# PNA's moments pass: squares in PSUM and scanned first, two banks for turning back, the next turn ahead of the group's turns back

### Which function is being tuned?

```python
m = jnp.concatenate([h[dst], h[src]], axis=-1) @ W_pre + b_pre
cnt = jax.ops.segment_sum(jnp.ones((m.shape[0],), m.dtype), dst, num_segments=n)
deg = jnp.maximum(cnt, 1.0)[:, None]
mean = jax.ops.segment_sum(m, dst, num_segments=n) / deg
mean_sq = jax.ops.segment_sum(m * m, dst, num_segments=n) / deg
std = jnp.sqrt(jax.nn.relu(mean_sq - mean * mean) + STD_EPS)
mn = jnp.where(has, jax.ops.segment_min(m, dst, num_segments=n), 0.0)
mx = jnp.where(has, jax.ops.segment_max(m, dst, num_segments=n), 0.0)
```

### What was edited?

The squares go to a PSUM tensor of one buffer instead of two SBUF buffers. The order of a group's parts becomes squares, sum, least, most. `BK` has two banks instead of three; the small product `UPTO` now lies in the first of them. TensorE turns group k+1 ahead of turning back group k, where it turned group k+2 behind it. ScalarE squares group k+1 after the first part of group k is copied. The waits for the buffers' last readers follow that order. The number and shapes of the operations stay as they were.

```diff
@@ -2060,7 +2060,9 @@
     name = "m_"
     Q = 4
     PARTS = 4
-    BANKS = 3
+    SUM, LEAST, MOST, SQUARES = range(PARTS)
+    TURNS = (SQUARES, SUM, LEAST, MOST)
+    BANKS = 2
     PAIRS = GROUP // 2
     with ExitStack() as ctx:
         def sb(n, shape, dt=F32):
@@ -2074,12 +2076,12 @@
         DOWN = sb("DOWN", [P, 2, SLOTS], BF16)
         XT = sb("XT", [P, 2, PARTS, SLOTS])
         XB = sb("XB", [P, 2, GROUP, PARTS, D])
-        SQT = fin.spare[:, 0:2 * SLOTS].rearrange("p (b c) -> p b c", b=2)
-        zero = fin.spare[:, 2 * SLOTS:2 * SLOTS + PARTS * D]
+        zero = fin.spare[:, 0:PARTS * D]
         big = sb("big", [P, 2])
         GT = ctx.enter_context(nc.psum_tensor(name + "GT", [P, 2, SLOTS], F32))
         BK = ctx.enter_context(nc.psum_tensor(name + "BK", [P, BANKS, 512], F32))
-        UPTO = ctx.enter_context(nc.psum_tensor(name + "UPTO", [P, 2, 3, TILES], F32))
+        SQT = ctx.enter_context(nc.psum_tensor(name + "SQT", [P, SLOTS], F32))
+        UPTO = BK[:, 0, 0:2 * 3 * TILES].rearrange("p (m c t) -> p m c t", m=2, c=3)
         whole = sb("whole", [P, TILES], I32)
         digits_i = sb("digits_i", [P, 3, TILES], I32)
         digits = sb("digits", [P, 3, TILES], BF16)
@@ -2109,8 +2111,8 @@
         def landings(k):
             return 16 * (min((k + 1) * GROUP, CHUNKS) - k * GROUP + k // Q * GROUP)
 
-        def halves(k, m):
-            return (PARTS * k + m) * 2
+        def halves(k, i):
+            return (PARTS * k + i) * 2
 
         with nc.Block() as block:
             @block.gpsimd
@@ -2160,20 +2162,21 @@
             def _(act):
                 def resets(k):
                     act.wait_ge(same_in[k % 4], 16 * (k // 4 + 1))
-                    wait(act, scanned, PARTS * (k - 2) + 3)
+                    wait(act, scanned, PARTS * (k - 1))
                     nc.scalar.activation(UP[:, k % 2], SAME[:, k % 4, :], ACT.Identity, bias=big[:, 0:1], scale=-BIG)
                     nc.scalar.activation(DOWN[:, k % 2], SAME[:, k % 4, :], ACT.Identity, bias=big[:, 1:2], scale=BIG).then_inc(reset_done, 1)
 
                 def squares(k):
                     act.wait_ge(gt_done, k + 1)
-                    wait(act, scanned, PARTS * (k - 1))
-                    nc.scalar.activation(SQT[:, k % 2], GT[:, k % 2], ACT.Square).then_inc(sq_done, 1)
-
-                def back(k, m):
+                    wait(act, scanned, PARTS * (k - 1) + 1)
+                    nc.scalar.activation(SQT[:], GT[:, k % 2], ACT.Square).then_inc(sq_done, 1)
+
+                def back(k, i):
+                    m = TURNS[i]
                     for h in range(2):
-                        n = halves(k, m) + h
+                        n = halves(k, i) + h
                         act.wait_ge(bk_done, n + 1)
-                        if m == 0 and k >= 2:
+                        if i == 0 and k >= 2:
                             for q in (2 * h, 2 * h + 1):
                                 act.wait_ge(stored[k % 2][q], 16 * (k // 2))
                         nc.scalar.copy(XB[:, k % 2, 4 * h:4 * h + 4, m, :], BK[:, n % BANKS, :].rearrange("p (s d) -> p s d", s=4)).then_inc(xb_done, 1)
@@ -2182,14 +2185,15 @@
                 resets(0)
                 resets(1)
                 squares(0)
-                squares(1)
                 act.wait_ge(chain, 1)
                 nc.scalar.activation(fin.s2, fin.rd, ACT.Ln, bias=g["ones"][:, 0:1]).then_inc(logs, 1)
                 for k in range(PICKS):
-                    for m in range(PARTS):
-                        back(k, m)
+                    back(k, 0)
+                    if k + 1 < PICKS:
+                        squares(k + 1)
+                    for i in range(1, PARTS):
+                        back(k, i)
                     if k + 2 < PICKS:
-                        squares(k + 2)
                         resets(k + 2)
                 nc.scalar.activation(sqrt_of[:], g["ones"][:, 0:1], ACT.Sqrt)
 
@@ -2233,13 +2237,14 @@
                     dve.wait_ge(same_in[k % 4], 16 * (k // 4 + 1))
                     dve.wait_ge(gt_done, k + 1)
                     dve.wait_ge(sq_done, k + 1)
-                    for m, (keep, rows, joined, op) in enumerate((
-                            (same, GT[:, c], ALU.mult, ALU.add), (UP[:, c], GT[:, c], ALU.add, ALU.min),
-                            (DOWN[:, c], GT[:, c], ALU.add, ALU.max), (same, SQT[:, c], ALU.mult, ALU.add))):
-                        if m == 1:
+                    scans = {SUM: (same, GT[:, c], ALU.mult, ALU.add), LEAST: (UP[:, c], GT[:, c], ALU.add, ALU.min),
+                             MOST: (DOWN[:, c], GT[:, c], ALU.add, ALU.max), SQUARES: (same, SQT[:], ALU.mult, ALU.add)}
+                    for i, m in enumerate(TURNS):
+                        keep, rows, joined, op = scans[m]
+                        if m == LEAST:
                             dve.wait_ge(reset_done, k + 1)
-                        wait(dve, scanned, PARTS * (k - 1) + m + 1)
-                        wait(dve, bk_done, halves(k - 2, m) + 2)
+                        wait(dve, scanned, PARTS * (k - 1) + i + 1)
+                        wait(dve, bk_done, halves(k - 2, i) + 2)
                         V.tensor_tensor_scan(out=XT[:, c, m, :], data0=keep, data1=rows,
                                              initial=XT[:, 1 - c, m, SLOTS - 1:SLOTS], op0=joined, op1=op).then_inc(scanned, 1)
                 dve.wait_ge(scanned, PARTS * PICKS)
@@ -2247,17 +2252,18 @@
             @block.tensor
             def _(pe):
                 def turn(k):
-                    wait(pe, scanned, PARTS * (k - 2) + 3)
+                    wait(pe, scanned, PARTS * (k - 1))
                     pe.wait_ge(gathered[k % Q], base[k % Q] + landings(k))
                     for s in range(GROUP):
                         ins = nc.tensor.transpose(GT[:, k % 2, s * P:(s + 1) * P], G[:, k % Q, s, :], g["eye"][:])
                     ins.then_inc(gt_done, 1)
 
-                def turn_back(k, m):
-
-                    pe.wait_ge(scanned, PARTS * k + m + 1)
+                def turn_back(k, i):
+
+                    m = TURNS[i]
+                    pe.wait_ge(scanned, PARTS * k + i + 1)
                     for h in range(2):
-                        n = halves(k, m) + h
+                        n = halves(k, i) + h
                         wait(pe, xb_done, n - BANKS + 1)
                         for s in range(4):
                             ins = nc.tensor.transpose(BK[:, n % BANKS, s * P:(s + 1) * P],
@@ -2266,17 +2272,16 @@
 
                 pe.wait_ge(start, 4)
                 turn(0)
-                turn(1)
                 pe.wait_ge(indexed, 3)
                 for m, rows in enumerate((not_later, all_ones)):
                     ins = nc.tensor.matmul(UPTO[:, m].rearrange("p c t -> p (c t)"), rows[:], digits[:].rearrange("p c t -> p (c t)"),
                                            start=True, stop=True)
                 ins.then_inc(ranked, 1)
                 for k in range(PICKS):
-                    for m in range(PARTS):
-                        turn_back(k, m)
-                    if k + 2 < PICKS:
-                        turn(k + 2)
+                    if k + 1 < PICKS:
+                        turn(k + 1)
+                    for i in range(PARTS):
+                        turn_back(k, i)
         sem.retire()
         for k in range(PICKS - Q, PICKS):
             g["rows_gathered"][k % Q] += landings(k)
```

### Where does the old version spend its time?

The page is one execution under the profiler, slowest core; times in us unless marked ns, Lnnn a source line. Parts: engine busy times, 40 slices in busy tenths (PEclk is TensorE's granted clock), DMA queues, the critical chain, the costliest instruction groups (busy, mean ns, idle before and its releaser), DMA issues. The chain is left out here.

```text
span 4753.5 us, 79156 instructions
## 1 busy us (share of the span) xinstructions
PE 3229.7 (68%) x19497; PEld 2761.8 (58%) x19497; DVE 3212.5 (68%) x7496; ACT 2330.0 (49%) x4887; POOL 3360.5 (71%) x3428
## 2 busy tenths in 40 slices
PE   4888888887433334436566656665597888888886
PEld 3666666666433333335455555555465777777776
DVE  5888888887533333345677778777656676667677
ACT  4776666664200000003566666666535566666665
POOL 4777777774777777776777777777523777777774
PEclk7555555556766656667777777777798788888887
DMA  7333333331222222222677777777732333333333
GB/s 141 87 88 88 87 87 88 88 88 36 64 55 55 55 56 55 55 56 66 200 250 254 252 247 256 250 260 250 257 111 65 79 83 81 81 80 82 82 82 75
DMA packets 368299, 567.20 MB, mean 119 GB/s; under 512 B 107028, under 2 KB 171191, under 8 KB 367860
## 3 DMA queue, kind: packets, MB, share of 16 engines
q1 hardware_dynamic: 254190, 332.06, 21.5%
q0 software_dynamic: 106720, 227.64, 20.0%
q10 hardware_dynamic: 6950, 2.44, 0.2%
HBM read 328.98 MB, written 230.89 MB: 118 GB/s over the span
## 5 line engine op out<-in xcount | busy, mean ns | idle before, releaser
L2121 POOL DMA_INDIRECT m_G<-dr_tab,chunk_src x782 | 878.9, 1124 | 247.1 <-issue 238.0
L896 POOL DMA_INDIRECT e_G<-dr_tab,src_idx x830 | 792.6, 955 | 272.4 <-issue 233.5
L896 POOL DMA_INDIRECT v_G<-dr_tab,src_idx x830 | 789.4, 951 | 253.4 <-issue 245.6
L1899 POOL DMA_INDIRECT s_G<-dr_tab,chunk_src x760 | 717.3, 944 | 235.5 <-issue 226.7
L2007 PE MATMUL s_OUT<-s_G,s_S 128*128 x1664 | 378.0, 419 | 557.9 <-POOLq L1892 511.3
L2007 PEld LDWEIGHTS s_OUT<-s_G,s_S 128*128 128x128 f32 x1664 | 353.0, 323 | 582.6 <-issue 582.6
L2263 PE MATMUL m_BK<-eye,m_XT 128*128 128x128 f32 x3136 | 544.4, 342 | 170.2 <-ACT m_XB L2179 160.7
L1953 DVE TENSOR_TENSOR ACC<-ACC,s_OUT 128x129 f32 x832 | 241.4, 290 | 591.5 <-PE s_OUT L2007 474.1
L2263 PEld LDWEIGHTS m_BK<-eye,m_XT 128*128 128x128 f32 x3136 | 487.8, 181 | 217.1 <-ACT m_XB L2179 187.7
L1329 PE MATMUL e_OUT<-e_RH,e_S 128*128 128x144 f32 x1664 | 512.6, 477 | 1.9 <-DVE e_RH L1215 1.9
L2456 ACT COPY f_AT<-r_TP 128x512 f32<-128x512 f32 (+1 forms) x13 | 7.2, 554 | 943.9 <-PE r_TP L2478 943.9
(11 more groups left out here) (377 smaller groups left out, 7226.4 us busy)
## 6 DMA issues: line engine op xcount, KB each, us to landing
dr_ends<-m_XB SPq DMA_DIRECT2D x392, 512.0 KB, 4.4
e_LR<-dr_row_loc SPq DMA_DIRECT2D x104, 256.0 KB
v_LR<-dr_row_loc SPq DMA_DIRECT2D x104, 256.0 KB
m_SAME<-dr_row_same SPq DMA_DIRECT2D x98, 256.0 KB, 5.7
s_G<-dr_tab SPq DMA_DIRECT2D x1408, 0.5 KB
s_G<-dr_tab ACTq DMA_DIRECT2D x1408, 0.5 KB
e_G<-dr_tab,src_idx POOLq DMA_INDIRECT x830
v_G<-dr_tab,src_idx POOLq DMA_INDIRECT x830
```

The costliest lines, as they stand in the source:

```text
L896: pool.indirect_dma_start(out=out, out_offset=None, in_=table, in_offset=bass.IndirectOffsetOnAxis(ap=g["src_idx"][:, step:step + 1], axis ...
L1899: pool.indirect_dma_start(out=G[:, c % (RING * GROUP), 0:D], out_offset=None, in_=table[:, :], in_offset=bass.IndirectOffsetOnAxis(ap=g["c ...
L2121: pool.indirect_dma_start(out=G[:, k % Q, c % GROUP, :], out_offset=None, in_=table[:, :], in_offset=bass.IndirectOffsetOnAxis(ap=g["chunk ...
```

### How fast was the old version?

| what | value |
|---|---|
| profiled execution's own time | 4755.44 us |
| span of its profile | 4753.5 us |
| GpSimd's gathers of this pass | 782 (762 of them between 2300.1 and 3391 us) |
| PE, PEld, DVE, ACT, POOL busy over the span | 68%, 58%, 68%, 49%, 71% |
| HBM traffic at 2500 to 3300 us | 253 GB/s |
| mean granted TensorE clock over the span | 0.706 |

### What was predicted before the run?

GpSimd was taken to bound the pass. From 4757.8 us, 98 x 1.3 = 127 us was subtracted (1.4 us a group lost, 0.1 allowed for waits), giving 4631 us, range 4608 to 4685.

### Did it help?

New time over old: 0.9713, so faster.

The changed kernel takes 4618.97 us (median of 4 runs, 4616.72 to 4628.26) against 4755.88 us for the kernel before in the same comparison. The ratio is 0.9713, 95% interval 0.9696 to 0.9730: 136.9 us less. The profiled execution was the longest of the four, 4628.26 us, with a span of 4626.2 us. It was already 7.5 us later when this pass began (first gather at 2282.5 us, before at 2275.0), so the pass is best measured from its own start.

The account below looks back on a forecast made before the run.

Parts of the forecast that it names:

- GpSimd bounds the pass: In this pass GpSimd's 782 gathers took 878.9 us, and all but 9 us of its 247.1 us idle is issue.
- The squares' scan shuts GpSimd out, because both its streams lie in SBUF: Scan of the squares: an overlapping gather took 2.17 us against 0.94; loss 141 us, 1.4 us of each group's 11.4.
- GpSimd's pace is then 8 x (0.94 + 0.30) = 9.95 us a group: Gathers of a group: with all four scans having a PSUM source, GpSimd should issue a group in 9.95 us.
- The others follow that pace: Other engines, per group: VectorE busy 9.0 us, ScalarE 7.2, TensorE 6.7, or 8.4 at its low pace.
- The traffic fits: DMA in this pass: would rise from 252 GB/s at share 0.76 to 289 at 0.87, expected to fit, though close.
- 0.1 us a group for waits with two banks: TensorE's short waits with two banks: 0.1 us a group allowed, though its group has over a microsecond spare.
- Turning and squaring the next group early keeps the scans fed with one buffer: Order of turns and squares: turning k+1 ahead and squaring it early keeps scans fed with a single squares buffer.
- The strongest way to the other side: TensorE, squares and ScalarE wait chained with two banks: 11.8 us a group, about 4795 us; chance of slower 0.05.

### Why was the prediction right, and where it was too careful?

The main cause: the scan of the squares read both of its streams from SBUF, and a gather that GpSimd started while it ran ended only 0.75 us after it, having taken 1.8 to 3.0 us instead of 0.94. GpSimd, whose gathers follow one another with 0.30 us between them, sets the pace of the pass. With the squares in PSUM the 782 gathers took 739.7 us instead of 878.9, 139.2 us less, and the kernel became 136.9 us faster, from 4755.9 to 4619.0 us. The forecast was 4631 us, 12 us too slow.

- *GpSimd bounds the pass.* Right. With the squares back in SBUF and a second scan that also read both streams from there, the mean gather was 1362 ns instead of the changed kernel's 946, and the kernel took 4942.6 us: the 325 us added to the gathers came out as 323.6 us of time. It was forecast at 4850 to 4910 us, because a second long gather was priced like the first and cost more.
- *The squares' scan shuts GpSimd out, because both its streams lie in SBUF.* This was assumed from one pair of rows, and the runs bear it out. With only the squares put back into SBUF the kernel took 4762.7 us and the mean gather was 1124 ns again. With ScalarE writing an equal copy to SBUF that no scan read, it took 4619.7 us at 944 ns, so the write is not the cause. Nor is it a 4-byte stream from SBUF as such: in another pass VectorE runs an operation of 1.2 us that reads one from SBUF and its other input from PSUM, and the 90 gathers that start during it take 0.94 to 0.95 us. The Trainium skill, in "SBUF — State Buffer", section "Who interferes with whom", says: "A DVE instruction with two SBUF inputs contends with a GpSimd instruction that reads SBUF". The trace agrees: from 2400 to 3200 us of the kernel before there are 70 such scans and 70 long gathers, each beside one. The same section infers that a `tensor_tensor` with both inputs in SBUF leaves the generation of DMA descriptors alone, because that needs the write interface. Here an indirect gather beside such a `tensor_tensor` took 1.39 us instead of 0.94; the gather also reads its row numbers from SBUF, and no run separates the two parts of its work.
- *GpSimd's pace is then 8 x (0.94 + 0.30) = 9.95 us a group.* With these rounded rows the product is 9.92; with the other pass's mean of 944 ns it is 9.95. Measured: 976.9 us from the first gather's start to the last's, / 781 x 8 = 10.0 us.
- *The others follow that pace.* Right: in 200 us of 20 groups VectorE was busy 180.4 us, 9.0 a group, ScalarE 7.3, TensorE 6.3. TensorE was cheaper than the 8.4 us that its slowest stretch before had given, at a granted clock of 0.85 against 0.78 before.
- *The traffic fits.* Forecast 289 GB/s at a share of 0.87, measured 289 at 0.86.
- *0.1 us a group for waits with two banks.* This is the term that was mis-sized. The loss of 1.4 us a group was read correctly and then cut to 1.3, which makes 127 us in place of 137. TensorE waited 149.2 us for ScalarE's copies with two banks, and 160.7 us with three in the kernel before. Such waits fit behind GpSimd: with the old order of turns and squares put back into the changed kernel they were 289.4 us, and the kernel took 4618.2 us all the same. Nothing had to be taken off.
- *Turning and squaring the next group early keeps the scans fed with one buffer.* This reason was wrong. With the old order of turns and squares, but the squares scanned first, the kernel took 4618.2 us. It is the scan order that matters: with the squares in PSUM but scanned last it took 4664.5 us, because each group's first scan waited 1.29 us for the squares and a group took 10.35 us.
- *The strongest way to the other side*, one chain of TensorE's transposes (8.4 us), the squares (1.0) and a wait for ScalarE (2.35), 11.8 us a group, did not come about. The transposes took 6.3 us, the longest wait for ScalarE's copies was 1.8 us, and a group took 10.0 us.

So the gain splits thus, by medians of several series, which differ by a few us: the place alone, with the two banks that make room for it, brings 93 us and nothing comes without it; the scan order adds 46 us (4664.5 to 4618.2) to the place; the early turn adds nothing.

### What carries over to other kernels?

When an engine that never waits sets the pace, compare the mean of its operation with the same operation elsewhere in the program, and look at what else runs during the long ones: here 1124 against 944 ns led to the one scan with both inputs in SBUF. Moving one input of that operation to PSUM cost nothing here on either engine: ScalarE's write took 1022 ns instead of 1025, a scan about 2.3 us either way. It did cost PSUM space, one squares buffer and one bank. If such a move leaves a single buffer, let its reader go first in the group, so that it can be filled again while the other readers run.

### What did the runs show of the hardware?

- The blocking has a fixed form. From 2400 to 3200 us there were 70 long gathers before, 70 with the squares put back into SBUF, and 120 with two scans a group that read both streams from there. Each of these started during such a scan, ended 0.75 to 0.76 us after the scan's end, and took 1.82 to 3.01 us instead of 0.94. It is one gather a scan. A gather that started less than 0.09 us into the scan could still get through in 0.94 us (10 of the 260 scans); then the next one, which also started during the scan, was held.
- A gather under way hardly hinders a scan. Of the 70 scans of the squares before, 54 began while a gather was running, and took 2.31 to 2.33 us like the scans with a PSUM stream. Only where a gather started 0.05 to 0.09 us after the scan and got through did the scan take 2.37 to 2.41 us. VectorE's rows therefore show almost nothing of the matter; it stands in GpSimd's.
- What a second such scan costs depends on where it meets the gathers: they started 0.14 to 0.16 us after its start each time and took about 2.93 us, against 2.37 us on average for the first. The forecast of about 4890 us, which priced the second like the first, fell 53 us short.
- It is neither the scan as such, nor the tensor, nor the 4-byte numbers. Two stretches of the kernel before, from other passes, show it:

```profile
128.06 0.68 DVE L1246 TENSOR_TENSOR e_eq_lo<-e_iota_rep,lo_f 125x1024 bf16<-125x1024 bf16 x1
128.17 1.39 POOL L896 DMA_INDIRECT e_G<-dr_tab,src_idx  x1 [0.30 <-issue]
```

```profile
1802.07 1.22 DVE L1965 TENSOR_TENSOR s_S<-s_NODES,loc 128x1024 f32<-128x1024 f32 x1
1802.65 0.94 POOL L1899 DMA_INDIRECT s_G<-dr_tab,chunk_src  x1 [0.30 <-issue]
```

The first operation is no scan and reads two 2-byte inputs from two other SBUF tensors; the gather is held and ends 0.82 us after it. Of 27 gathers that started during such operations, the 22 that took 0.96 us or more all ended 0.81 to 0.82 us after them. The second operation reads 4-byte numbers, `loc` from SBUF and `s_NODES` from PSUM, and holds up none of the 90 gathers that started while it ran, 104 times in all. What the held gathers have in common is a VectorE operation with both inputs in SBUF. These rows are from traces of the program as it is; no run changed one of these operations alone.
